# Attention block: products of probabilities and values, one key tile at a time or two

### What does this kernel compute?

```python
q = (x @ Wq.T + bq).reshape(B, T, H, D)
k = (x @ Wk.T + bk).reshape(B, T, H, D)
v = (x @ Wv.T + bv).reshape(B, T, H, D)
scores = jnp.einsum('bqhd,bkhd->bhqk', q, k) * attn_scale[0]
scores = jnp.where(mask[None, None], -jnp.inf, scores)   # causal within and across chunks of 64
attn = jax.nn.softmax(scores, axis=-1)
out = jnp.einsum('bhqk,bkhd->bqhd', attn, v).reshape(B, T, C)
return out @ Wo.T + bo
```

### What was edited?

The four calls of `values` of the group before stood at four places of the list: tile 3 behind the first unit of `scores_ahead`, tile 2 between the third and the fourth unit of `scores_T`, tile 1 between the fifth and the sixth, and tile 0 behind the eighth. Now tile 2 follows tile 3 directly, and tile 1 stands directly ahead of tile 0. The order of the tiles, the operations and the waits inside the calls are the same; only TensorE's list is touched.

```diff
                     scores_ahead(0)
                     if has_before:
                         values(*before, 3)
+                        values(*before, 2)
                     scores_T(b, g, 0)
...
                     scores_T(b, g, 2)
-                    if has_before:
-                        values(*before, 2)
                     scores_T(b, g, 3)
                     scores_ahead(2)
                     if g == 1 and tail:
                         o_transposes(b - 1, 3, use("otr3"))
                     scores_T(b, g, 4)
-                    if has_before:
-                        values(*before, 1)
                     scores_T(b, g, 5)
                     scores_ahead(3)
...
                     scores_ahead(4)
                     scores_T(b, g, 7)
                     if has_before:
+                        values(*before, 1)
                         values(*before, 0)
```

### What did one profiled run look like?

One profiled execution on the slowest core, in us unless ns is written; L12 is line 12 of the kernel. 1 busy time (PEld: TensorE's weight loads), 2 busy tenths in 40 slices (PEclk: granted clock), 3 DMA queues, 4 the chain that ended last, 5 costly groups with the idle time before them and its releaser, 6 DMA issues.

```text
span 646.9 us, 12320 instructions
## 1 busy us (share of the span) xinstructions
PE 585.2 (90%) x3624; PEld 380.1 (59%) x3624; DVE 469.2 (73%) x941; ACT 363.6 (56%) x649; POOL 306.9 (47%) x449
## 2 busy tenths in 40 slices
PE   3588999999999999999999999868998889999993
PEld 2254556556556556556556556436876557787772
DVE  3776676976966877877877768894697977767764
ACT  3065776666666566666666666634556345555451
POOL 5724444544533633633643543543473435646563
PEclk9679999999989999999999989969999989999998
DMA  8321211220220220220310312000002011011001
GB/s 271 96 36 20 53 28 21 55 58 18 52 60 14 53 61 13 54 43 23 62 34 33 62 34 100 2 32 2 32 2 82 1 49 50 1 49 49 17 0 32
DMA packets 20716, 28.33 MB, mean 44 GB/s; under 512 B 4272, under 2 KB 9040, under 8 KB 20560
## 3 DMA queue, kind: packets, MB, share of 16 engines
q1 hardware_dynamic: 20688, 28.00, 17.8%
HBM read 9.11 MB, written 6.29 MB: 24 GB/s over the span
## 4 chain that ended last, share of the span: by engine, by line
PE 63%; DVE 15%; POOL 8%; issue 7%; ACT 5%; DMA 1%; SPq 0%; DVEq 0%; POOLq 0%; ACTq 0%
PE ps_b L472 11%; PE ps_o L488 10%; PE ps_a L439 9%; DVE negmax L953 4%; PE ps_a L399 4%; PE ps_a L400 4%; PE ps_a L401 4%; PE ps_a L442 4%; PE ps_m L498 2%; POOL km L1389 2%; DVE after L915 2%; PE ps_o L399 2%; POOL rstd L1266 2%; PE ps_o L400 2%; PE ps_o L401 2%
## 5 line engine op out<-in xcount | busy, mean ns | idle before, releaser
L760 ACT ACTIVATE pt<-ps_b 128x512 f32<-128x512 f32 (+1 forms) x352 | 190.9, 559 | 124.7 <-PE ps_b L472 120.5
L953 DVE TENSOR_REDUCE negmax<-ps_a 128x2 f32<-128x1024 f32 (+2 forms) x192 | 196.8, 1040 | 48.1 <-PE ps_a L442 46.0
L472 PE MATMUL ps_b<-qd,km 104*128 104x256 f32 (+3 forms) x512 | 167.5, 386 | 5.7 <-ACT pt L760 4.5
L1389 POOL TENSOR_TENSOR km<-pt,km 128x512 fp32r<-128x512 f32 x72 | 93.1, 1293 | 89.1 <-ACT km L851 88.1
L439 PE MATMUL ps_a<-km,qd 96*128 96x512 f32 (+1 forms) x352 | 116.2, 405 | 14.1 <-DMA km<-qk_split 7.3
L472 PEld LDWEIGHTS ps_b<-qd,km 104*128 104x128 f32 x512 | 84.7, 194 | 73.0 <-ACT pt L760 36.4
L1289 POOL TENSOR_SCALAR_AFFINE_SELECT pt<-pt 64x512 f32<-64x512 f32 x128 | 88.4, 691 | 75.8 <-ACT pt L760 55.5
L488 PE MATMUL ps_o<-pt,vaug 128*32 128x512 f32 (+3 forms) x1024 | 96.5, 451 | 2.6 <-POOL pt L1294 2.6
L844 ACT ACTIVATE pt<-ps_a,b13c 128x512 f32<-128x512 f32 x72 | 49.4, 688 | 62.9 <-PE ps_a L401 62.0
L439 PEld LDWEIGHTS ps_a<-km,qd 96*128 96x128 f32 x352 | 63.2, 199 | 20.7 <-DVE negmax L953 10.5
L1185 DVE SCALAR_TENSOR_TENSOR pt<-ps_a,b13c,pt 128x512 f32<-128x512 f32 x64 | 47.8, 747 | 37.1 <-PE ps_b L617 32.5
(11 more groups left out here) (142 smaller groups left out, 806.8 us busy)
## 6 DMA issues: line engine op xcount, KB each, us to landing
qd<-qk_split SPq DMA_DIRECT2D x32, 128.0 KB
km<-qk_split SPq DMA_DIRECT2D x128, 32.0 KB
qd<-qk_split SPq DMA_DIRECT2D x32, 64.0 KB
km<-qk_split SPq DMA_DIRECT2D x128, 16.0 KB
xfT_kept<-xfs_hi SPq DMA_DIRECT2D x8, 256.0 KB, 2.1
xfT_kept<-xfs_lo SPq DMA_DIRECT2D x8, 256.0 KB, 2.2
xfT_hi<-xfT_kept SPq DMA_DIRECT2D x8, 256.0 KB, 3.2
xfT_lo<-xfT_kept SPq DMA_DIRECT2D x8, 256.0 KB, 3.4
```

Source lines behind the costliest of these rows:

```text
L472: last = nc.tensor.matmul(bank[:, i * width:i * width + width], km[0:ROWS_SHIFTED, g, j, P * k:P * k + P], qd[0:ROWS_SHIFTED, g, 0:width], ...
L760: nc.scalar.activation(pt[:, k, heads[0]:heads[0] + len(heads), T - width:T], src, ACT.Exp).then_inc(exps_done, 1)
L953: nc.vector.tensor_reduce(negmax[:, g % 2, t, heads[0]:heads[0] + len(heads)], src, AX.X, ALU.max, negate=True).then_inc(maxes_done, 1)
L1389: nc.gpsimd.tensor_tensor(h_lo[p % 3], hbuf[p % 3], h_hi[p % 3].bitcast(F32), ALU.subtract).then_inc(h_split, 1)
```

### How long did it take before?

| | |
|---|---|
| time, median of 3 runs | 651.19 us (649.55 to 655.57) |
| profiled execution | 648.89 us, span 646.9 us |
| TensorE busy | 585.2 us (90%) |
| VectorE busy | 469.2 us (73%) |
| ScalarE busy | 363.6 us (56%) |
| GpSimd busy | 306.9 us (47%) |
| TensorE waiting for VectorE's maxima at `scores`, 60 to 438 us | 5.6 us, 11 times, longest 0.7 |
| TensorE waiting for ScalarE's exponentials at `scores_T`, same stretch | 4.5 us, 10 times, longest 0.5 |
| TensorE waiting for GpSimd's masks at `values`, same stretch | 1.8 us, 4 times, longest 0.9 |

### What did the forecast say?

The prediction took TensorE to set the pace where the change acts, unless another engine then did. Minus 15 us from joins plus 16 us of waits on VectorE came near zero: 651 us, with 639 to 661 for 8 in 10.

### Faster or slower?

Slower: a run takes 1.9% more time than it did.

The kernel after takes 663.25 us (median of 4 runs, 660.80 to 664.20), the kernel before 653.11 us on the same chip (4 runs): 10.14 us more by the medians, and 1.0188 times as long, with a 95% interval of 1.014 to 1.0236. The forecast was 651 us with 639 to 661.

A forecast was written before the change was run, and what follows sets the result against it.

The forecast's parts named there:

- about 15 us saved by two joins in 31 groups: TensorE's value matmuls: each join of two calls saves about 0.25 us, 0.5 us per group, in 31 groups.
- 16 us given back in waits: TensorE waits on VectorE: 1.6 us more in five batches' first groups, 1.1 us in seven batches' third groups.
- TensorE is the bottleneck where the change acts: In 200 to 250 us TensorE, busy 48.56 of 50 us, sets the pace unless another engine then does.
- Joining saves about 0.5 us per group: Fewer switches between full-array score and 32-column value matmuls on TensorE: about 0.25 us per join, 0.5 us per group.
- First and third groups of a batch lose to VectorE's late third maximum: Score unit waits for the third maximum: about 1.9 us in first groups, about 1.1 us in third groups.
- the unit that the forecast named: First group's score unit at 241.45, waiting 0.24 us for the third maximum before; about 1.9 us forecast.
- Second and fourth groups keep their gain, since ScalarE and VectorE have slack there: In second and fourth groups the joining gain, 0.5 us per group, stays without added waits.
- its own terms: Whole-kernel sum of joining savings and added VectorE waits: minus 15 plus 16 us, near zero.

### Why was the prediction wrong?

The forecast was 651 us, from about 15 us saved by two joins in 31 groups and 16 us given back in waits. Measured were 663.25 us against 653.11 us: 10.14 us more by the medians, 1.9% by the ratio of the runs (interval 1.4 to 2.4%).

**The main cause** is the move of key tile 2 to the head of the group, where it delays ScalarE and VectorE and no longer fills TensorE's time while they work. With that move alone the kernel took 660.51 us against 651.94 us, and a batch of four groups 51.10 us, against 51.18 us with both moves and 49.37 us before. With tile 1's move alone it took 650.39 us against 651.94 us and a batch 49.50 us. At the head tile 2 delays everything that ScalarE and VectorE start from by 0.65 us (1.64 us instead of 0.99 us from tile 3 to the next score unit), and 0.96 us of work (from the third unit of transposed scores to the fourth: 1.20 us with tile 2 between them, about 0.24 us without) is missing ahead of the places where TensorE needs their results.

**TensorE is the bottleneck where the change acts**: right before the change (48.56 of 50 us busy at a granted clock of 1.00), and less so after it (46.33 of 50 us at the same clock). A saving on a bottleneck engine is kept only while the next one has slack.

**Joining saves about 0.5 us per group**: right in size. With half of the exponentials' and maxima's columns left out, so that little waiting is left in a fourth group, that group took 11.15 us with joined and 11.71 us with separate products, some 0.28 us for each of the two joins. The Trainium skill, TensorEngine Tiling (Array Packing), Key Properties, says that changing the tiling mode drains TensorE. By that rule, each join saves a drain on the way from and to the full-array products; the trace agrees that joining saves time, and does not show what part of it is a drain.

**First and third groups of a batch lose to VectorE's late third maximum**: right in the net loss, and only in part in where TensorE waits. Forecast were about +1.1 us for first groups (1.6 us more waiting, 0.5 us saved) and +0.6 us for third groups; measured were +1.07 and +0.66 us. The maximum came 0.65 us later, as against 0.75 us forecast. But in first groups only 0.72 us of the wait stands at the unit that the forecast named (the fifth unit of scores, which needs the PSUM tile that the third maximum reads), where 1.9 us was forecast: 0.55 us stands ahead of it, where the fourth unit of transposed scores waits for ScalarE, which has two copies of transposed activations to make between its first and second exponential, and some 0.4 us more (an estimate from the starts of the units) at the sixth. In third groups 0.50 us of wait stands at that unit, where 1.1 us was forecast. The net loss comes out all the same, since the maximum sets when the unit starts, and waits ahead of it only take from the wait at it: in a first group the unit starts 0.64 us later (7.63 us after the group's start, 6.99 before), and what follows takes 0.43 us longer (5.50 us, 5.07 before), because tile 1 now stands there. With tile 1's move alone first groups lost 0.42 us, but second groups gained 0.23 us.

**"Second and fourth groups keep their gain, since ScalarE and VectorE have slack there"**: this step failed. They were forecast to gain 0.5 us each; second groups lost 0.17 us and fourth groups gained 0.09 us.

- In second groups the output transposes behind the third score unit use the PSUM bank of the query projection, and so wait for VectorE's low part of it, which waits for ScalarE's copy. Tile 2 had stood between. Without it TensorE waited 0.63 us there, with tile 2's move alone too, and still 0.65 us with the short exponentials and maxima. The forecast followed the waits for maxima and left out this one.
- In fourth groups ScalarE idles 2.79 us at the head and then makes six exponentials without a gap. Two pairs of neighbouring units of transposed scores (the third and fourth, the fifth and sixth) take 0.82 us and 0.77 us, where each pair takes 0.55 us with exponentials of half the width. Over the whole span ScalarE is busy 55% of the time and seems to have slack; within that stretch it had none.

Put together, 0.67 us in the six second groups that have a query projection and about 0.4 us in eight fourth groups are some 7 us that the sum lacked; its own terms gave 1 us. Attention took 9.97 us more. A part of the remaining 2 us stands in the first of the 31 groups, which took 15.03 us instead of 13.57 us: over its first 4 us the granted clock was 0.59, where it was 1.00 before, and tiles 3 and 2 took 3.21 us instead of the 1.71 us of later groups. Why the clock was low there stays open. The kernel before also had two first groups at low clocks (13.41 us at 0.87 and 12.61 us at 0.86, where the kernel after took 13.13 us and 11.41 us at 1.00), so the difference of the two traces is not the loss of the order alone.

That tile 2's place at the head is the cause, and not the missing work between neighbouring score units alone, is shown by tiles 2 and 1 joined in the middle: there, too, nothing stands between those units, and the kernel took 650.80 us against 650.39 us. That run also shows that a saving can end in a wait: the wait for the fourth group's first unit, 0.70 us before, was 0.99 us. How much of the loss is the late start and how much the work missing ahead of the waits was not separated: putting the first units ahead of both tiles left the batch at 51.20 us, because the first exponential then waited for tile 3's values, whose probabilities it overwrites.

### What carries over to other kernels?

In a program where one engine's list also sets the pace of the others, a piece of work has a price of its own and a second one by its place: ahead of the instruction that starts the other engines it delays them, behind it it hides their latency. Before joining pieces to save a switch, list every wait between the old and the new place, those for a shared PSUM bank as well as those for the data, and subtract the moved work from the slack of each. Slack has to be read from the stretch after the head, not from an engine's share of the whole.

### What did the runs show that was not expected?

- Halving the columns of exponentials and maxima took out only two thirds of the loss per batch (from 1.81 to 0.6 us): among what is left are the wait for the low part of the queries (0.65 us) and waits for exponentials and maxima that are shorter, but not gone (0.28 us and 0.46 us in first groups).
- Half of the columns is not half of the time: an exponential of 512 columns took 0.60 us and one of 256 columns 0.38 us.
